# A chunked state-space layer: the within-chunk products in two PSUM banks and in one stretch a chunk

**Trace summary.** One profiled execution on the slowest core, in us unless ns is written; L12 is line 12 of the kernel. 1 busy time (PEld: TensorE's weight loads), 2 busy tenths in 40 slices (PEclk: granted clock), 3 DMA queues, 4 the chain that ended last, 5 costly groups with the idle time before them and its releaser, 6 DMA issues. The chain is left out here.

```text
span 3095.6 us, 58280 instructions
## 1 busy us (share of the span) xinstructions
PE 2962.1 (96%) x20956; PEld 2505.3 (81%) x20956; DVE 2214.1 (72%) x4141; ACT 1729.6 (56%) x3519; POOL 302.6 (10%) x260
## 2 busy tenths in 40 slices
PE   8999999999999999999579999999999999999999
PEld 7787777778777777777358988988988988988988
DVE  6999999999999999999674555555545545545544
ACT  5888887888878888888622332332322323323323
POOL 0111111111111111111000000000000000000000
PEclk8999999999999999999789999999999999999999
DMA  3122212212211221221510110110110110110110
GB/s 112 71 75 96 96 55 89 96 55 88 96 72 71 96 83 61 96 96 48 187 55 31 52 55 30 51 54 30 51 54 30 51 52 29 54 52 29 54 41 14
DMA packets 64916, 201.96 MB, mean 65 GB/s; under 512 B 9600, under 2 KB 11008, under 8 KB 56080
## 3 DMA queue, kind: packets, MB, share of 16 engines
q1 hardware_dynamic: 64800, 200.74, 17.5%
HBM read 149.86 MB, written 50.86 MB: 65 GB/s over the span
## 5 line engine op out<-in xcount | busy, mean ns | idle before, releaser
L1433 PE MATMUL q<-x2T_hi,fc 128*128 128x256 f32 x2048 | 518.8, 287 | 2.3 <-ACT r L1501 1.3
L1434 PE MATMUL q<-x2T_lo,fc 128*128 128x256 f32 x2048 | 508.0, 281 | 0.0
L1445 PE MATMUL q<-proj,r_hi 128*128 128x512 f32 x1024 | 408.4, 399 | 0.0
L1445 PE MATMUL q<-proj,r_lo 128*128 128x512 f32 x1024 | 403.6, 394 | 0.0
L860 DVE SCALAR_TENSOR_TENSOR acc<-raw,cw,acc 128x256 f32<-128x256 f32 x960 | 393.0, 477 | 4.2 <-ACT acc L656 3.6
L1433 PEld LDWEIGHTS q<-x2T_hi,fc 128*128 128x128 f32 x2048 | 387.7, 189 | 3.0 <-ACT r L1501 1.6
L109 PE MATMUL ps_x<-xnT_hi,w_hi 128*128 128x256 f32 x1280 | 387.9, 303 | 1.5 <-DVE xnT_lo L804 1.5
L1434 PEld LDWEIGHTS q<-x2T_lo,fc 128*128 128x128 f32 x2048 | 388.1, 189 | 0.0
L109 PE MATMUL ps_x<-xnT_lo,w_hi 128*128 128x256 f32 x1280 | 360.8, 282 | 0.0
L109 PE MATMUL ps_x<-xnT_hi,w_lo 128*128 128x256 f32 x1280 | 360.8, 282 | 0.0
L697 ACT ACTIVATE e_buf<-e_buf,cum 128x128 f32<-128x128 f32 x1024 | 325.4, 393 | 56.4 <-DMA e_buf<-acs_dram 56.4
(11 more groups left out here) (188 smaller groups left out, 6445.6 us busy)
## 6 DMA issues: line engine op xcount, KB each, us to landing
e_buf<-acs_dram SPq DMA_DIRECT2D x64, 1024.0 KB, 4.9
gated_dram<-y SPq DMA_DIRECT2D x64, 512.0 KB, 2.6
y_in<-gated_dram SPq DMA_DIRECT2D x32, 1024.0 KB, 6.7
x_in<-x_dram SPq DMA_DIRECT2D x32, 512.0 KB, 4.5
x<-x_dram SPq DMA_DIRECT2D x32, 512.0 KB, 3.5
out_dram<-o_buf SPq DMA_DIRECT2D x64, 256.0 KB, 2.1
fc_src<-w_fc_dram SPq DMA_DIRECT2D x4, 1024.0 KB, 7.9
proj_src<-w_proj_dram SPq DMA_DIRECT2D x4, 1024.0 KB, 15.8
```

The lines of the kernel that those rows point to most:

```text
L1433: pe.matmul(dst, w, xnT_hi[:, k, :], start=(k == 0), stop=False)
L1434: pe.matmul(dst, w, xnT_lo[:, k, :], start=False, stop=False)
L1445: ins = pe.matmul(ps_d[c][:, :], t[:, f, c * P:(c + 1) * P], proj[:, f, :], start=(f == 0 and t is r_hi), stop=(f == MF - 1 and t is r_lo))
```

**Timings so far.**

| what | us |
|---|---|
| median of 3 runs | 3103.12 (3098.97 to 3104.92) |
| profiled execution, its own time | 3097.43 |
| its span | 3095.6 |
| VectorE busy in the stretch 300 to 800 us | 467.84 of 500 |
| TensorE busy in the same stretch | 476.80 of 500 |
| ScalarE busy in the same stretch | 412.11 of 500 |
| TensorE busy in the stretch 1700 to 3000 us (second phase) | 1300.00 of 1300 |
| TensorE waiting for VectorE's normalised input (L796), 300 to 1300 us | 32.0 in 22 waits |
| TensorE waiting for VectorE's `from_state` (L910), 300 to 1300 us | 14.0 in 10 waits |

**Task.**

```python
zxbcdt = layernorm(u) @ in_proj_w.T          # z, xBC (conv over 4 taps, silu), dt (softplus)
A_cs = cumsum(dt * A)                        # inside a chunk of 128
scores = (C @ B.T)[..., None] * Lmat * dt    # Lmat = exp(A_cs_i - A_cs_j), causal
y  = einsum('bcijh,bcjhp->bcihp', scores, x)               # within-chunk products
y += (C @ state) * exp(A_cs); state = state * decay + B.T @ (dt * decay_end * x)
y  = rmsnorm((y + D * x) * silu(z)) @ out_proj_w.T
```

**Patch.**

`ps_i` becomes two banks, one for each half of the heads, and the rotating banks go from four to three; the dt projection moves out of the rotation into `ps_t`. On TensorE the four quads of within-chunk products of a chunk run one after the other, behind the chunk's state products (chunk 1: also behind two x transposes). On VectorE the additions of these products move behind both state additions. Sixteen matmuls of the warm-up are gone.

```diff
-        ps_x = [ps(f"ps_x{i}") for i in range(4)]
+        ps_x = [ps(f"ps_x{i}") for i in range(3)]
-        ps_i = ps("ps_i")
+        ps_i = [ps(f"ps_i{g}") for g in range(G2)]
...
                 def project_dt(u):
-                    x_free(u, ("dt", 0))
-                    both_parts(pe, x_bank(u, ("dt", 0))[0:HL, 0:TOK], w_dt, xnT_hi, xnT_lo
+                    wait(pe, lo_ready, u, CH)
+                    both_parts(pe, ps_t[0:HL, 0:TOK], w_dt, xnT_hi, xnT_lo
...
                 def intra(u, c, q):
+                    g = q // 2
                     if q % 2 == 0:
-                        wait(pe, y_intra, u, G2 * c + q // 2)
+                        wait(pe, y_intra, u, G2 * c + g - 1)
...
-                            ins = pe.matmul(ps_i[rows, o:o + HD], e_buf[:, c, q, h, rows],
+                            ins = pe.matmul(ps_i[g][rows, o:o + HD], e_buf[:, c, q, h, rows],
...
 # TensorE's step
                     off_diagonal(u, 0, 1)
-                    intra(u, 0, 0)
-                    intra(u, 0, 1)
                     new_state(u, 0, 0)
                     next_x(4)
                     new_state(u, 0, 1)
                     if more:
                         project_dt(n)
-                    intra(u, 0, 2)
-                    intra(u, 0, 3)
+                    for q in range(NQ):
+                        intra(u, 0, q)
                     next_z(0)
...
                     next_z(3)
-                    intra(u, 1, 0)
-                    intra(u, 1, 1)
                     if more:
                         cumulate(n)
                     transpose_xn(n.ahead(1), 0)
...
                     new_state(u, 1, 1)
                     next_turned(0)
                     next_turned(1)
-                    intra(u, 1, 2)
+                    for q in range(NQ):
+                        intra(u, 1, q)
                     transpose_xn(n.ahead(1), 1)
-                    intra(u, 1, 3)
                     next_turned(2)
...
 # VectorE's step
                     mask(u, 0, 1)
-                    add_intra(u, 0, 0)
                     next_conv(3)
...
                     add_state(u, 0, 1)
+                    add_intra(u, 0, 0)
                     add_intra(u, 0, 1)
...
                     mask(u, 1, 1)
-                    add_intra(u, 1, 0)
                     if more:
                         cum_copy(n)
                         xn_low(n.ahead(1), 0)
...
                         xn_low(n.ahead(1), 1)
+                    add_state(u, 1, 1)
+                    add_intra(u, 1, 0)
                     add_intra(u, 1, 1)
-                    add_state(u, 1, 1)
                     finish(u, 1)
```

More of the change, by code:

```diff
@@ L278, in phase1 @@
         yg_v = yg.rearrange("b (i c p) d -> b i c p d", c=CH, p=P)
-        X_ORDER = ([("x", i) for i in range(PAIRS)] + [("dt", 0)] + [("z", i) for i in range(CH * G2)]
+        X_ORDER = ([("x", i) for i in range(PAIRS)] + [("z", i) for i in range(CH * G2)]
                    + [("cum", 0)] + [("xT", i) for i in range(PAIRS)])
         NX = len(X_ORDER)
-        X_FREED = {"dt": dt_vT, "x": tap_ready, "cum": cum_ready, "z": z_copied, "xT": x_tok_ready}
+        X_FREED = {"x": tap_ready, "cum": cum_ready, "z": z_copied, "xT": x_tok_ready}
         def x_bank(u, use):
-            return ps_x[(u.b * NX + X_ORDER.index(use)) % 4]
+            return ps_x[(u.b * NX + X_ORDER.index(use)) % 3]
         with nc.Block() as block:
@@ L379, in x_free @@
                 def x_free(u, use):
-                    j = X_ORDER.index(use) - 4
+                    j = X_ORDER.index(use) - 3
                     w = u if j >= 0 else u.back(1)
@@ L531, in warm_up @@
                                       start=True, stop=True)
[L532 to L536, removed]
                 def step(u):
@@ L810, in dt_bias @@
                     wait(dve, dt_ps, u, 1)
-                    dve.tensor_scalar(vT[0:HL, :], x_bank(u, ("dt", 0))[0:HL, 0:TOK], bias_dt[:, 0:1], None,
+                    dve.tensor_scalar(vT[0:HL, :], ps_t[0:HL, 0:TOK], bias_dt[:, 0:1], None,
                                       ALU.add).then_inc(dt_vT.sem, 1)
@@ L932, in add_intra @@
                     s = y[:, c, g * 512:(g + 1) * 512]
-                    dve.tensor_tensor(s, ps_i[:, :], s, ALU.add).then_inc(y_intra.sem, 1)
+                    dve.tensor_tensor(s, ps_i[g][:, :], s, ALU.add).then_inc(y_intra.sem, 1)
                 def finish(u, c):
```

**Estimate beforehand.** VectorE was taken to bound the first phase. 30 steps idling 1.9 us cost 57 us, less some 3 us around the softplus: 3103 + 54 = 3157 us, range 3125 to 3175.

**Outcome.** Change in run time: +1.8%.

| | before | after |
|---|---|---|
| median, us | 3103.1 (3098.97 to 3104.92) | 3158.61 (3155.51 to 3161.27) |
| ratio | 1 | 1.018 (95% interval 1.0163 to 1.0198) |
| span of the profiled execution, us | 3095.6 | 3155.8 |
| VectorE busy, 300 to 1300 us | 938.20 | 903.95 |
| TensorE busy, 300 to 1300 us | 952.78 | 917.61 |

The change costs 55 us. One run of the experiment with the banks alone took 4145.63 us at a granted clock of 0.651; it is left out of that ratio. The second phase is untouched: TensorE is again busy for 1300.00 of the 1300 us from 1700 on.

A forecast was written before the change was run, and what follows sets the result against it.

The forecast's parts named there:

- VectorE sets the pace of the first phase: First 32 units: VectorE busy 94% from 300 to 800 us, none of its waits over 1000 us for TensorE.
- The three rotating banks, the moved dt projection and the shorter warm-up are nearly free: Three banks look free, each projection's bank being copied out several us before it is needed; shorter warm-up under 3 us.
- The second transpose starts about 1.6 us later and VectorE idles about 1.9 us a unit for it: Chunk 1: transpose behind four quads starts near 834.3, not 832.69; VectorE idles 1.9 us in 30 steps, 57 us.
- No new VectorE wait in chunk 0: Chunk 0: the within-chunk sums move to where their products are long done, so VectorE gains no wait.
- Nothing upstream shifts to absorb the wait: Chunk 1: the first transpose hangs on VectorE's own order, so each unit ends about 1.9 us later.
- Some 3 us won around the softplus: Shorter waits around the softplus take some 3 us off the 57 us loss.
- The forecast's strongest way to a faster kernel: TensorE's queue holds VectorE back more than inferred; two chunk 0 stalls won, about 1 us a unit: 3075 us; faster 0.09.

The follow-up runs named there:

- the experiment with the banks alone: Kernel before with the change's PSUM banks, dt projection in `ps_t` and shorter warm-up, old order of work kept: 3100.97 us, ratio 0.9999.

**Why the prediction came out, and where its steps missed.**

The forecast was 3157 us, slower by 54, and 3158.61 us were measured, slower by 55 (ratio 1.018, 1.0163 to 1.0198). **The main cause is the one it named: in chunk 1 the second transpose of the coming input stands on TensorE behind four quads of within-chunk products, and VectorE, which sets the pace, idles until ScalarE has copied that transpose.** This wait grew from 5.2 us in 4 times to 41.9 us in 20 times over 1000 us of the first phase. With that transpose alone put back ahead of the products, and all else of the change kept, the kernel took 3091.93 us, 0.9971 of the kernel before; with it after two of the four quads, 1.008; and in the kernel before, with this transpose alone moved so that it started 1.4 us later, 1.0051. Point by point:

- **VectorE sets the pace of the first phase.** Right. It lost 34.25 us of busy time per 1000 us (938.20 to 903.95) to new waits in its own queue. In the changed kernel with the transpose put first TensorE waits longer there for VectorE's normalised input than before the change (40.9 against 32.0 us per 1000 us), and the kernel is not slower.
- **The three rotating banks, the moved dt projection and the shorter warm-up are nearly free.** Right: with these alone in the old order the ratio was 0.9999 (0.9989 to 1.0009).
- **The second transpose starts about 1.6 us later and VectorE idles about 1.9 us a unit for it.** The mechanism was right, and the mean close (41.9 us / 20 = 2.1), but it is a mixture of two sizes. At the full clock the wait is 1.59 us, 0.3 less than forecast: VectorE took up the low part 6.51 us after the first transpose (817.34 to 823.85) where 6.7 had been worked out, and it had become free about 0.1 us later than worked out. In 6 of 20 units it is 3.16 to 3.30 us, where the granted clock fell to its lower level (0.56 in such a stretch, 1.00 in another) behind TensorE's 1.8 us of idle at the first transpose, and the state products took 3.0 to 3.6 us in place of 1.88. The forecast left the clock out. The kernel before has such units too (4 of 22, a wait of 1.28 us each), so it could be read beforehand.
- **No new VectorE wait in chunk 0.** None came there, but one came in chunk 1, where the forecast had no term for it. In nearly every second unit VectorE waits 0.8 us for the decay factors of chunk 1 (7.4 us in 9 waits; none by that name before). In ScalarE's order the copies of the z projection stand ahead of those factors; the z projection now stands behind four quads of chunk 0, and ScalarE's wait for it grew from 29.6 to 58.6 us. That alone does not make VectorE wait: with the transpose put first ScalarE waits as long for it (57.6 us) and VectorE's wait is gone. What went with it is ScalarE's wait for the x projections, 15.3 us before, 42.6 in the changed kernel and 17.1 with the transpose first. That the two have to come together is argued from these numbers and was not tried by itself.
- **Nothing upstream shifts to absorb the wait.** This step missed. The gap at the end of a loop turn, 31.2 us in 11 before, was 19.3 us in 10, so 0.9 us came back in each turn of two units.
- **Some 3 us won around the softplus.** Not won: 11.2 us in 21 waits against 11.1 in 22.

The sum by units, over ten whole loop turns (20 units) of each kernel, from 339 us before and from 354 us in the new one: the wait at the second transpose is 41.9 against 5.2 us (+1.84 us a unit), the one for the decay factors 7.4 against none (+0.37), the one at the softplus 11.0 against 10.1 (+0.05), the loop-end gap 19.2 against 28.0 (-0.44): +1.81 us a unit, 54 us in the 30 units that have this transpose, against 55 measured. The twenty units themselves took 955.53 against 914.02 us, 2.08 us a unit (the spans of the two profiled executions differ by 60 us, 3155.8 against 3095.6); 0.27 us of that is in no wait listed here and stays open. The forecast had 1.9 us a unit less 0.1 for the softplus, so its total comes as close as it does by luck in part: what it left out on one side (+0.50 for the waits at the low clock, +0.37 for the decay factors) was about made up for on the other (-0.44 for the shorter gap, -0.31 for the shorter wait at the full clock, -0.26 for the waits that the kernel before had already).

The forecast's strongest way to a faster kernel, fewer stalls of TensorE in chunk 0, did not come about: with the products gone from there, TensorE waited 40.9 us for VectorE's `from_state` over the 1000 us instead of 14.0. The work that had filled the wait stood elsewhere.

**What to carry to other kernels.**

First find the engine whose queue has next to no waits for the others; only what ends a wait of that engine, or makes one, counts. When work is gathered into one stretch on an engine with slack, look at what stands behind the stretch: a 0.66 us transpose that feeds the busy engine through a third one has to go ahead of it, and here the place of that one line made the difference between 1.018 and 0.997 of the time before. Work taken out of a place where an engine waits anyway can turn into idle time there, as TensorE's wait for `from_state` did here (14.0 to 40.9 us per 1000 us), and into delay where it goes.

**What the hardware showed that was not expected.**

**The gap at the end of a loop turn goes with what the DMA queues do.** VectorE's last operation before the jump back ended at 792.15 in a turn of the kernel before and at 828.93 in one of the new kernel; the next started at 795.24 and 830.86. Windows of the two gaps (last columns: granted clock, DMA share, GB/s), first before:

```profile
792.20:794.00 1.80, 1.80 (x18) 1.80 (x17) 0.00 (x0) 1.77 (x6) 1.71 (x1) 1.00 0.96 391
794.00:795.20 1.20, 1.20 (x13) 1.20 (x12) 0.00 (x0) 1.20 (x4) 0.00 (x0) 1.00 0.81 265
```

and the share of busy DMA time in the new kernel from 828 to 832 us, in 40 slices of 0.1 us:

```profile
DMA  1120010310000000000679979979699939639989
```

In the 3.10 us gap the DMA engines moved 391 and 265 GB/s, loads of the decay rows and of the next input and a store of `y`; in the 1.93 us gap they were nearly idle until 829.9 us. From 300 to 1300 us nine gaps of the kernel before are 2.92 to 3.14 us long and two are 1.93 and 2.07; those of the new one are 1.91 to 1.97. The first microsecond tells them apart: in the nine the DMA engines were busy for 0.71 to 0.99 of it, in the two for 0.00, as in every gap of the new kernel. One of the two, in the kernel before:

```profile
702.29:703.29 1.00, 1.00 (x11) 1.00 (x10) 0.00 (x1) 0.93 (x2) 1.00 (x1) 1.00 0.00 0
```

The DMA view lists one packet of the instruction queue at each gap: inside the nine long ones, 0.8 to 1.2 us after VectorE stopped, and in the 0.5 us ahead of the short ones. In the gap from 792.15 it was moved between 793.14 and 793.34 us, in the one from 828.93 between 828.73 and 828.93: VectorE went on 1.9 to 2.1 us behind it both times. The Trainium skill, Runtime: NRT & Kernel Launch, section "Instruction fetch mechanics", says that a taken branch to a target outside the fetched pages forces a DMA fetch before the engine can go on. The trace agrees so far that no engine or semaphore is named for the gap ("issue") and that the gap is longer where an instruction packet comes later. For which engine the packet was is not shown, and that it queues behind the other transfers is argued from this coincidence: no run changed the transfers alone.

**The low clock came after short idle times.** In the new kernel, from 300 to 1300 us, TensorE stood idle at the first transpose of every unit: 1.78 us in 11 units (1.79 in one of them) and 1.90 or 1.91 us in the 10 others. In 7 of the 11 the two 512-wide state products behind it took 3.0 to 3.6 us (granted clock 0.56 from 339 to 341 us, behind one of them); in the other 4, and in all 10 with the longer idle time, they took 1.88. So the length of this one wait does not tell which unit will fall.
